# Trainium2 graph attention layer: a comparison of a later step placed inside a two-instruction chain of VectorE, and a check moved by one round

### What is the reference?

```python
# x: [50000, 128] f32; src, dst: [50000] int32 (sorted by dst); 4 heads of 32; qW, kW, vW: [128, 128]
h = relu(layernorm(x))                       # eps 1e-5
q = (h[src] @ qW).reshape(-1, 4, 32)
k = (h[dst] @ kW).reshape(-1, 4, 32)
v = (h[dst] @ vW).reshape(-1, 4, 32)
att = exp(clip(einsum("ehd,ehd->eh", q, k), -10, 10))
norm = segment_sum(att, src, num_segments=50000)[src]
res = ((att / (norm + 1e-8))[:, :, None] * v).reshape(-1, 128)
out = x + segment_sum(res, src, num_segments=50000)
```

### Which lines change?

`rank` no longer holds the cast: it stands in a function `row` of its own, and the comparison of step g + 2 (`hot`) is issued between the mask and the cast. The reduction that looks whether any stream's last place is filled (`t_last`) is issued in the second round of the squeeze rather than ahead of the first. Each engine's work is otherwise the same, and no instruction is added or dropped.

```diff
--- before.py
+++ after.py
@@ -616,6 +616,8 @@
                 dve.wait_ge(se_seen, g + 1)
                 dve.tensor_tensor(e_rank[:, g % GB, :], e_count[:, g % GB, :], mask_i[:, EG * g:EG * g + EG],
                                   ALU.bitwise_and).then_inc(se_rank, 1)
+
+            def row(g):
                 dve.wait_ge(se_rank, g + 1)
                 dve.tensor_copy(e_row[:, g % GB, :], e_rank[:, g % GB, :]).then_inc(se_row, 1)
 
@@ -646,6 +648,7 @@
                     rank(g)
                     if g + 2 < NG:
                         hot(g + 2)
+                    row(g)
                 if dense(g):
                     parts = parts_of(g)
                     dve.wait_ge(sn_x[b], 16 * (g // GB) + (32 if parts % 16 else 16))
@@ -821,7 +824,6 @@
         def squeeze_vector(dve):
             table_vector(dve, len(SPANS) - 2)
             dve.wait_ge(st_all, FIELDS * (len(SPANS) - 1))
-            dve.tensor_reduce(t_last[:], t_all[:, :, :, CAP - 1], AX_XY, ALU.max).then_inc(st_last, 1)
             for r in range(ROUNDS):
                 source = t_left[:] if r else t_row[:, 0]
                 dve.max(t_slots[:, 0, 8 * r:8 * r + 8], source).then_inc(st_top, 1)
@@ -829,6 +831,8 @@
                 if r + 1 < ROUNDS:
                     dve.match_replace(t_left[:], t_slots[:, 0, 8 * r:8 * r + 8], source, 0.0).then_inc(st_left, 1)
                     dve.wait_ge(st_left, r + 1)
+                if r == 1:
+                    dve.tensor_reduce(t_last[:], t_all[:, :, :, CAP - 1], AX_XY, ALU.max).then_inc(st_last, 1)
                 if r == ROUNDS // 2:
                     dve.wait_ge(st_last, 1)
                     dve.wait_ge(st_count, FIELDS)
```

### What did one profiled run look like?

One profiled execution on the slowest core, in us unless ns is written; L12 is line 12 of the kernel. 1 busy time (PEld: TensorE's weight loads), 2 busy tenths in 40 slices (PEclk: granted clock), 3 DMA queues, 4 the chain that ended last, 5 costly groups with the idle time before them and its releaser, 6 DMA issues.

```text
span 966.8 us, 26867 instructions
## 1 busy us (share of the span) xinstructions
PE 867.4 (90%) x6056; PEld 734.8 (76%) x6056; DVE 886.8 (92%) x3110; ACT 806.2 (83%) x2459; POOL 685.1 (71%) x965
## 2 busy tenths in 40 slices
PE   4999999999983999999999999999998999999997
PEld 1677677777762888878888887888887888888886
DVE  8999999999988799999999999999998988888888
ACT  2999999999993888888888888888887988888885
POOL 4777777767732777777777777777777777777773
PEclk9999999999995899999999999999999999999999
DMA  3788888888864466666666666666666666666663
GB/s 116 241 292 290 273 286 297 280 284 288 285 233 126 124 170 168 176 165 174 178 163 171 171 167 171 176 172 172 167 172 158 186 174 175 172 174 174 171 175 100
DMA packets 199504, 188.63 MB, mean 195 GB/s; under 512 B 21602, under 2 KB 172506, under 8 KB 199448
## 3 DMA queue, kind: packets, MB, share of 16 engines
q1 hardware_dynamic: 183063, 154.43, 51.6%
q0 software_dynamic: 16384, 33.55, 14.9%
HBM read 111.01 MB, written 76.89 MB: 194 GB/s over the span
## 4 chain that ended last, share of the span: by engine, by line
issue 32%; DVE 26%; POOL 24%; ACT 7%; PE 6%; DMA 4%; POOLq 0%; DVEq 0%; ACTq 0%
POOL a_h L899 24%; DVE n_stats L653 6%; DVE e_count L611 4%; DMA a_h<-h_rows,a_idx 4%; ACT n_h L690 3%; DVE e_hot L605 2%; DVE n_q L639 2%; DVE e_put L632 2%; DVE e_one L625 1%; PE p_q L773 1%; DVE t_left L830 1%; DVE t_slots L827 1%; ACT n_q L679 1%; ACT n_hT L674 1%; DVE a_att L956 1%
## 5 line engine op out<-in xcount | busy, mean ns | idle before, releaser
L899 POOL DMA_INDIRECT a_h<-h_rows,a_idx x512 | 490.7, 958 | 179.0 <-issue 146.3
L1015 ACT ACTIVATE a_T<-p_tab 128x512 f32<-128x512 f32 x256 | 152.6, 596 | 63.3 <-PE p_tab L1075 57.1
L1054 PEld LDWEIGHTS p_q<-a_res,a_hot 128*98 128x98 f32 x1024 | 139.2, 165 | 37.1 <-DVE a_mean L969 11.6
L1054 PE MATMUL p_q<-a_res,a_hot 128*98 128x132 f32 x1024 | 158.8, 278 | 9.3 <-DVE a_res L975 7.2
L1021 ACT ACTIVATE a_off<-iota_f,place_col 128x98 f32<-128x98 f32 x512 | 161.8, 367 | 0.0
L690 ACT ACTIVATE n_h<-n_x,n_bias,n_rstd 128x128 f32<-128x128 f32 (+1 forms) x392 | 160.3, 481 | 0.3 <-POOL n_bias L593 0.3
L1064 PE MATMUL p_hT<-a_q,a_T 98*128 98x128 f32 x1024 | 157.1, 276 | 0.7 <-ACT a_T L1015 0.7
L1072 PE MATMUL p_tab<-ident,a_h 128*128 128x128 f32 x512 | 104.7, 286 | 45.4 <-DMA a_h<-h_rows,a_idx 41.8
L1064 PEld LDWEIGHTS p_hT<-a_q,a_T 98*128 98x128 f32 x1024 | 136.1, 192 | 1.4 <-ACT a_T L1015 1.1
L1081 PE MATMUL p_rank<-kv_w,a_T 128*128 128x256 f32 x512 | 132.8, 382 | 0.0
L1081 PE MATMUL p_tab<-kv_w,a_T 128*128 128x256 f32 x512 | 131.7, 380 | 0.0
(11 more groups left out here) (122 smaller groups left out, 1533.3 us busy)
## 6 DMA issues: line engine op xcount, KB each, us to landing
a_q<-q_rows SPq DMA_DIRECT2D x256, 98.0 KB
a_x<-in_x SPq DMA_DIRECT2D x255, 98.0 KB
out<-a_out SPq DMA_DIRECT2D x255, 98.0 KB
n_x<-in_x SPq DMA_DIRECT2D x48, 512.0 KB, 4.2
h_rows<-n_h SPq DMA_DIRECT2D x48, 512.0 KB, 5.1
q_rows<-n_q SPq DMA_DIRECT2D x48, 512.0 KB, 5.1
a_h<-h_rows,a_idx POOLq DMA_INDIRECT x512
n_x<-in_x SPq DMA_DIRECT2D x1, 384.0 KB
```

Source lines behind the costliest of these rows:

```text
L899: pool.indirect_dma_start(a_h[0:rows, b, j, :], None, h_dram, bass.IndirectOffsetOnAxis(ap=a_idx[0:rows, b, j:j + 1], axis=0)).then_inc(sa ...
L1015: act.activation(a_T[:, bh % 2].rearrange("p a b -> p (a b)"), p_aT[bh % 2][:], ACT.Relu).then_inc(sa_Tc, 1)
L1054: last = pe.matmul(p_sum[0:BUCKET, j * W:(j + 1) * W], a_hot[:, bp, j, :], a_res[:, c, j, :], start=True, stop=True)
```

### What were the times without the change?

| | |
|---|---|
| median of 3 runs | 969.6 us (969.45 to 970.96) |
| the profiled execution | 968.57 us, span 966.8 us |
| busy share of the span | PE 90%, DVE 92%, ACT 83%, POOL 71% |
| window 100 to 200 us (first stage): PE, DVE, ACT, POOL busy | 93.72, 96.89, 91.92, 72.22 us |
| window 300 to 325 us (between the stages) | 12.97, 17.61, 11.48, 14.34 us |
| window 500 to 967 us (second stage) | 430.39, 420.18, 388.26, 343.47 us |
| granted TensorE clock, mean | 0.983 |

### What was expected?

DVE was taken to set the first stage's step up to about step 38, with TensorE and ScalarE following only part of its saving. 1.8 us from steps plus 1.0 from table reads gave 2.8, so 966.8 us, range 964.7 to 969.5.

### Faster or slower?

About level: a run takes 0.44% less time than it did.

The changed kernel takes 965.33 us (median of 6 runs, 963.92 to 966.56), against 969.6 us before: 4.3 us less, a ratio of 0.9956 with a 95% interval of 0.9945 to 0.9967, so 3.2 to 5.3 us. The profiled execution took 966.56 us with a span of 964.8 us.

The account below looks back on a forecast made before the run.

Parts of the forecast that it names:

- DVE's saving of 0.12 us a step: First stage to about step 38: comparison between mask and cast covers the cast's wait, 0.20 - 0.08 = 0.12 us of DVE.
- TensorE and ScalarE follow only part of it: First stage: their step is 5.42 us where ScalarE does both copies, so they follow only 0.05 to 0.06 us.
- 36 alike steps: First stage up to about step 38: some 36 steps gain 0.05 us each, about 1.8 us.
- the table reads: First stage: DVE gets ahead and absorbs part of two table reads of 0.87 us, about 1.0 us of 1.7.
- The moved reduction: Squeeze: the reduction stays on DVE's path between instructions that depend on each other, so it gains zero.
- The strongest rival: First stage: TensorE's round already limits at 5.46 to 5.48 us; under 1.5 us gained, about 968.5 us; within 0.2% had 0.32.

### Why was the prediction right, and which term was mis-sized?

The forecast was 966.8 us within 964.7 to 969.5 us, faster by over 0.2% with a chance of 0.62. Measured were 965.33 us, 4.3 us (3.2 to 5.3) or 0.44% less than before.

**The main cause.** The comparison now fills the time in which the cast waited for the mask. The cast had started 0.20 us behind the mask; the comparison now starts 0.09 us behind it, and DVE's step went from 5.48 to 5.36 us. DVE set the step before the change: with ScalarE's copy of q shortened by 0.22 us in the old kernel, the step stayed at 5.47 us. With the comparison moved and the reduction left in its place the kernel took 965.61 us, the time of the whole change, so the moved comparison is all of it.

**DVE's saving of 0.12 us a step: right.** The timeline before gave it (mask to cast 0.20 us, cast to the next, independent instruction 0.08 us), and it came out as 0.12 us. The Trainium skill, "VectorE: DVE Perf Modes", section "The DRAIN you can't avoid", reports that eight copies on DVE took the same time with a semaphore after each as with one after the last only, so that the semaphore cost nothing there. In this kernel the wait for the instruction in front has a price: an instruction of 0.17 us that waits for such a one starts 0.20 us behind it, and one that does not wait 0.08 to 0.09 us behind, and for these short instructions the measurement decides.

**TensorE and ScalarE follow only part of it: right.** The forecast let them follow 0.05 to 0.06 us a step, since their step was 5.42 us where DVE does not copy q. After the change it is 5.42 to 5.43 us in the alike steps, and the chain of waits runs through matmuls and ScalarE's copy of q. The proof comes from two sides. With two of the eight statistics left out of the changed kernel, DVE has 0.4 us less to do in every step, and the last table read starts only 0.02 us earlier; DVE's `e_one` is recorded 0.45 us longer instead, held by GpSimd's multiply, which itself comes behind a wait for ScalarE. With ScalarE's copy of q shortened by 0.22 us in the changed kernel, the step falls from 5.42 to 5.39 us and the chain of waits runs through DVE again. DVE's busy share of 97% with no wait in its timeline, in the old and in the changed kernel, does not tell the two apart: it was 97% as well in the kernel with two statistics left out.

**The term that was mis-sized: the steps.** The forecast had 36 alike steps with 0.05 us each, 1.8 us, and 1.0 us for the table reads. Counted by ScalarE's copies of q, one a step, the first stage gained 3.7 us:

- First steps, 0.92 us by the fifth copy. Of that, 0.40 us is there at the first copy. DVE's first three steps, in which it copies no q, became 0.20 to 0.22 us shorter (the third went from 5.27 to 5.05 us) and not 0.12, since the comparison comes 0.20 us earlier and GpSimd's multiply, which follows it, holds DVE's `e_one`: in the third `e_one` ends 0.29 us behind the multiply before and 0.28 us after. The next four copies gained 0.10 to 0.21 us each: their distances were 5.46 to 5.56 us and became 5.35 to 5.43 us. DVE does not set these either after the change, since they stayed the same with two statistics left out. The forecast had 0.05 us a step here.
- The two steps ahead of a new table, 0.36 and 0.41 us. There TensorE skips four matmuls of 512 columns (`complete`), about 0.86 us at the rate of the others (1.73 us for eight). Before, it then waited 0.31 and 0.37 us for DVE's copy of q; after the change DVE is ahead and that wait is gone (the steps are 4.96 and 4.97 instead of 5.32 and 5.38 us). The forecast had not seen these steps at all.
- The two table reads, 0.94 us (0.47 us each, with the ordinary saving of those steps in it) against 1.0 us: right. DVE's reading still lengthens DVE's own step by 0.8 us, but TensorE no longer waits for it: the step behind is 5.42 us, where it was 5.89 us.
- All other steps, 1.10 us, mostly 0.05 us each. Right behind two late copies there was nothing to gain, since the old kernel already ran at 5.42 to 5.43 us there.

So the cap of 0.05 us a step was forecast rightly, and it was applied to all 36 steps. These steps without the table reads brought 2.8 us where the sum had 1.8. Of the first stage's 3.7 us, 0.9 were missing from the forecast.

**The moved reduction: zero, as forecast.** From the last table read to the end of the squeeze it is 19.10 us before, 19.11 us after, and 19.10 us with the reduction put back.

**The strongest rival, that TensorE's own round was the limit at 5.46 us before, was wrong.** The time would have been about 968.5 us, and it was 965.33. TensorE's round without DVE is 5.42 us, and in the old kernel with ScalarE's copy shortened the step did not move.

The first stage accounts for 3.7 us of the 4.3. The rest lies inside the interval and inside the spread of the second stage, 662.3 to 664.4 us in six profiled executions.

### What carries over to other kernels?

Look for a short instruction that waits for the one in front of it (here it started 0.20 us behind, an independent one 0.08 us), and put an independent instruction between the two. What that is worth is the distance to the next loop of waits, here 0.06 of 0.12 us a step, plus all places where the step is uneven: the run-in, steps in which another engine has less to do, and bursts of the relieved engine that its new lead absorbs. Go through the steps that differ one by one; here they brought more (2.6 us) than the ones that are alike (1.1 us). To learn whether an engine sets the pace, take work away from it and look at the spacing of the steps, not at its busy share.

### What did the runs show of the hardware?

An element-wise multiply of GpSimd (`e_unit`, 1.89 us) held a DVE comparison of two SBUF tensors in bf16. `e_one` is 0.41 us long by itself. Where GpSimd's multiply was still running, it was recorded with up to 1.08 us in the changed kernel and up to 1.47 us with two statistics left out, and where it was lengthened by over 0.05 us, it ended 0.27 to 0.29 us behind the multiply. One such step of the kernel before:

```profile
246.31 0.78 DVE L625 TENSOR_TENSOR e_one<-ranks_b,e_row 128x512 bf16<-128x512 bf16 x1
```

GpSimd's multiply started there at 244.91 us and ended at 246.80 us. The statistics and the copy of q, with one input each, ran beside it at their usual length (1.25 us for six, 0.67 us). The wait is not shown as one: it is part of the instruction's duration, so the engine looks busy. The Trainium skill, "SBUF — State Buffer", section "Who interferes with whom", says that a DVE instruction with two SBUF inputs contends with a GpSimd instruction that reads SBUF, and that the one which comes second is blocked. The trace agrees: 0.78 instead of 0.41 us here.

It goes the other way too. GpSimd's `n_bias` is 0.20 us long by itself. In the changed kernel, where it started 0.06 us behind the start of DVE's comparison `e_hot` (34.15 and 34.09 us), it was recorded with 0.69 us and ended 0.07 us behind it, and wherever it was lengthened it ended 0.05 to 0.07 us behind `e_hot`.
